# Attention with half of the key blocks of P transposed by DMAs, and the values three pairs behind the scores

**Profile.** How to read it: one execution, slowest core, us unless ns; L and a number is a source line. 1 busy time by engine, 2 the same in 40 slices (tenths; PEclk the granted TensorE clock), 3 DMA queues, 4 the chain that set the end, 5 groups by cost and what they waited for, 6 DMA issues and landing times.

```text
span 2854.1 us, 38177 instructions; the slowest of 8 cores (2847.6 to 2854.1 us)
## 1 busy us (share of the span) xinstructions
PE 2824.0 (99%) x13600; PEld 1300.4 (46%) x13600; DVE 1419.5 (50%) x2119; ACT 683.0 (24%) x1055; POOL 226.2 (8%) x432
## 2 busy tenths in 40 slices
PE   8999999999999999999999999999999999999998
PEld 3444444454444444444444444444444444444443
DVE  2333343457884444464444425885444464444414
ACT  2333333363331111111111203331111111111101
POOL 1000000100000000000000010000000000000000
PEclk9999999999999999999999999999999999999999
DMA  9330334764445555555555576445555555555554
GB/s 194 61 60 9 51 60 74 118 184 96 83 81 84 89 89 88 85 86 86 86 88 89 94 134 136 83 81 88 87 86 87 89 85 85 89 86 86 88 118 111
DMA packets 82278, 260.68 MB, mean 91 GB/s; under 512 B 18224, under 2 KB 18608, under 8 KB 81840
## 3 DMA queue, kind: packets, MB, share of 16 engines
q0 software_dynamic: 61632, 223.37, 46.9%
q1 hardware_dynamic: 17728, 26.23, 3.0%
q10 hardware_dynamic: 2736, 8.65, 1.0%
HBM read 466.88 MB, written 12.58 MB: 168 GB/s over the span
## 4 chain that ended last, share of the span: by engine, by line
PE 97%; DMA 2%; DVE 0%; issue 0%; ACT 0%; SPq 0%; DVEq 0%; POOLq 0%; ACTq 0%
PE ps L673 52%; PE ps L597 9%; PE ps L437 8%; PE ps L409 8%; PE ps L563 7%; PE ps L615 6%; PE ps L513 2%; PE ps L684 2%; PE pst L422 1%; PE ps L485 1%; DMA wb<-w3t 1%; DMA wkf<-wk 1%; PE ps L475 1%; DMA wb<-h1t 0%; PE pst L458 0%
## 5 line engine op out<-in xcount | busy, mean ns | idle before, releaser
L725 DVE TENSOR_TENSOR wadd<-wb 128x1536 bf16<-128x1536 bf16 x248 | 237.2, 957 | 704.7 <-PE ps L673 650.4
L673 PE MATMUL ps<-hid,wadd 128*128 128x512 bf16 x1984 | 509.1, 379 | 0.8 <-DVE wsub L726 0.8
L673 PE MATMUL ps<-fadd,wsub 128*128 128x512 bf16 x1984 | 468.7, 379 | 0.0
L673 PE MATMUL ps<-fsub,wb 128*128 128x512 bf16 x1984 | 468.7, 379 | 0.0
L673 PEld LDWEIGHTS ps<-hid,wadd 128*128 128x128 bf16 x1984 | 194.0, 98 | 235.1 <-issue 1.2
L673 PEld LDWEIGHTS ps<-fadd,wsub 128*128 128x128 bf16 x1984 | 194.1, 98 | 234.1
L673 PEld LDWEIGHTS ps<-fsub,wb 128*128 128x128 bf16 x1984 | 194.1, 98 | 234.1
L1127 ACT COPY tmp<-ps 128x512 f32<-128x512 f32 x62 | 36.3, 585 | 1009.8 <-PE ps L673 1009.8
L597 PE MATMUL ps<-x1fm,wb 128*128 128x512 bf16 x1152 | 253.5, 379 | 1.6 <-DVE y L901 1.6
L673 PE MATMUL ps<-fadd,wadd 128*128 128x512 bf16 x992 | 254.6, 379 | 0.0
L437 PE MATMUL ps<-rxk,ptb 128*128 128x512 bf16 x1088 | 246.6, 379 | 2.8 <-DVE oacc L880 2.8
(11 more groups left out here) (122 smaller groups left out, 2409.3 us busy)
## 6 DMA issues: line engine op xcount, KB each, us to landing
wb<-h1t POOLq DMA_DIRECT2D x128, 512.0 KB, 5.1
wb<-h2t POOLq DMA_DIRECT2D x128, 512.0 KB, 5.1
wb<-wblk POOLq DMA_DIRECT2D x64, 512.0 KB, 5.1
rxt<-xkt POOLq DMA_DIRECT2D x32, 512.0 KB, 13.1
rxk<-xk POOLq DMA_DIRECT2D x32, 512.0 KB, 13.5
wb<-w3t POOLq DMA_DIRECT2D x24, 512.0 KB, 5.5
xqt<-xqtok ACTq DMA_DIRECT2D x16, 512.0 KB, 3.5
out<-z SPq DMA_DIRECT2D x16, 512.0 KB, 2.7
```

The costliest lines, as they stand in the source:

```text
L673: x = e.matmul(ps[:, (n % 8) * 512:(n % 8 + 1) * 512], wf[:, wi, k, :], af[:, ai, 4 * q + k, :], start=(q == 0 and k == 0), stop=(q == 3 a ...
L725: e.tensor_add(out=self.wadd[hp % 2][:], in0=raw[:, 0:3], in1=raw[:, 1:4]).then_inc(s["wsum"], 1)
```

**Timings so far.**

| What | Value |
|---|---|
| Time, median of 3 runs | 2856.85 us (2855.61 to 2857.63) |
| Profiled execution | 2855.6 us |
| Its span, slowest core | 2854.1 us (cores: 2847.6 to 2854.1) |
| TensorE busy | 2824.0 us, 99% of the span |
| VectorE, ScalarE, GpSimd busy | 1419.5, 683.0, 226.2 us |
| Chain that ended last | PE 97%, DMA 2% |
| Scores L409, values L437, P's transposes L422 in the chain | 8%, 8%, 1% |
| Granted TensorE clock, mean | 0.999 on every core |

**Reference program.**

```python
def _layernorm(x, axis=-1, eps=1e-5):
    m = jnp.mean(x, axis=axis, keepdims=True)
    v = jnp.var(x, axis=axis, keepdims=True)
    return (x - m) / jnp.sqrt(v + eps)
...
        kv = x @ W.T
        K, V = (kv[..., :d], kv[..., d:])
        n = x.shape[-2]
        causal = jnp.tril(jnp.ones((n, n), dtype=bool))
        mask = jnp.where(causal, jnp.float32(0.0), -jnp.inf).astype(x.dtype)
        scores = jnp.einsum('bqd,bkd->bqk', x, K) + mask
        attn = jax.nn.softmax(scores, axis=-1)
        return x + jnp.einsum('bqk,bkd->bqd', attn, V)
...
        def _tlin(x, w, s):
            return jnp.einsum('bsi,oi->bso', x, w) * s
        h = jax.nn.silu(_tlin(x, w1_w, w1_s)) * _tlin(x, w2_w, w2_s)
        h = jax.nn.gelu(_tlin(h, h1_w, h1_s), approximate=False)
        h = jax.nn.gelu(_tlin(h, h2_w, h2_s), approximate=False)
        return _tlin(h, w3_w, w3_s)
...
    x = _layernorm(x + _L0_attn_ref(x, L0_attn_W), axis=-1)
    x = _layernorm(x + _L0_ffn_ref(x, L0_ffn_w1_w, L0_ffn_w1_s, L0_ffn_w2_w, L0_ffn_w2_s, L0_ffn_h1_w, L0_ffn_h1_s, L0_ffn_h2_w, L0_ffn_h2_s, L0_ffn_w3_w, L0_ffn_w3_s), axis=-1)
    return x
```

**Patch.** For every pair the upper half of the key blocks of P (four of eight, or two of four) is no longer transposed by TensorE but by DMA transposes from SBUF to SBUF, one for each block of 128 x 128, on SyncE's queue. TensorE's transposes and ScalarE's copy take the lower half alone. The product with x runs three pairs behind the scores instead of two. P and P transposed have four buffers each, instead of three and two; the new ones lie in space that the feed-forward part uses later. The product waits for the DMAs ahead of its first upper block.

```diff
--- before.py
+++ after.py
@@ -32,6 +32,14 @@
 UPD = [sum(not f for f in FIRST[:p]) for p in range(NPAIR + 1)]
 FIN = [sum(DIAG[:p]) for p in range(NPAIR + 1)]
 FINAL_PAIR = [p for p in range(NPAIR) if DIAG[p]]
+
+BLOCKS = [4 * h for h in HALVES]
+BY_DMA = [n // 2 for n in BLOCKS]
+
+NPB = 4
+LAG = 3
+
+PT_DMAS = [sum(BY_DMA[x] for x in range(p % NPB, p + 1, NPB)) for p in range(NPAIR)]
 
 
 
@@ -222,8 +230,9 @@
         self.fsub = at("fsub", RQ_O, [128, 2, 16, 512], BF16)
         self.z = at("z", RQ_O, [128, 8, 1024], F32)
 
-        self.psb = [at(f"psb{i}", C_O + 2 * i * KB1, [128, 1024], BF16) for i in range(3)]
-        self.ptb = [at(f"ptb{i}", C_O + (6 + 2 * i) * KB1, [128, 1024], BF16) for i in range(2)]
+        self.psb = [at(f"psb{i}", (C_O + 2 * i * KB1) if i < 3 else SUM_O, [128, 1024], BF16) for i in range(NPB)]
+        self.ptb = [at(f"ptb{i}", (C_O + 6 * KB1 if i < 2 else SUM_O - 2 * KB1) + 2 * i * KB1, [128, 1024], BF16)
+                    for i in range(NPB)]
         self.dm = at("dm", C_O + 10 * KB1, [128, 512], BF16)
         self.idf = at("idf", C_O + 11 * KB1, [128, 128], F32)
 
@@ -243,7 +252,7 @@
 
         names = (
             "small eps first0 first1 first2 first3 first4 first5 first6 first7 first_v first_a cast_id ld0 ld1 ld2 ld3 ld4 ld5 ld6 ld7 q_mm q_ev_a q_ev_v "
-            "s_mm t_mm o_mm rmax negm alpha expd pt_ev acc lsum linv norm "
+            "s_mm t_mm o_mm rmax negm alpha expd pt_ev pt_dma0 pt_dma1 pt_dma2 pt_dma3 acc lsum linv norm "
             "xq_ld0 xq_ld1 f_t f_pt f_mm f_y f_bn f_mv f_lnv f_rstd f_nb f_x1 xt_mm xt_ev rows_st late x1_ld "
             "up_mm ucopied ucomb usum xform silu gate fadd0 fsub0 fadd1 fsub1 wsum h_mm copied comb gelu dn_mm z_mul z_add z_bn z_mv z_lnv z_rstd z_nb z_last z_out store").split()
         self.s = {n: nc.alloc_semaphore(name=n) for n in names}
@@ -300,6 +309,15 @@
                 e.wait_ge(s[f"first{o - 3}"], 32)
             e.dma_start(out=self.xqf[o][:], in_=self.d_xq[0, o // 4][:, o % 4, :]).then_inc(s[f"first{o}"], 16)
             e.dma_start(out=self.wkf[o][:], in_=self.d_wk[o // 2][:, o % 2, :]).then_inc(s[f"first{o}"], 16)
+
+        for p in range(NPAIR):
+            e.wait_ge(s["expd"], p + 1)
+            if p >= NPB:
+                e.wait_ge(s["o_mm"], p - NPB + 1)
+            for q in range(BLOCKS[p] - BY_DMA[p], BLOCKS[p]):
+                e.dma_start(out=self.ptb[p % NPB][:, q * 128:(q + 1) * 128],
+                            in_=self.psb[p % NPB][:, q * 128:(q + 1) * 128],
+                            transpose=True).then_inc(s[f"pt_dma{p % NPB}"], 16)
 
         for m in range(NSLOT):
             e.wait_ge(s["f_x1"], m + 1)
@@ -418,9 +436,9 @@
         e.wait_ge(s["expd"], p + 1)
         if p >= 2:
             e.wait_ge(s["pt_ev"], p - 1)
-        for q in range(4 * HALVES[p]):
+        for q in range(BLOCKS[p] - BY_DMA[p]):
             i = e.transpose(self.pst[2 + p % 2][:, q * 128:(q + 1) * 128],
-                            self.psb[p % 3][:, q * 128:(q + 1) * 128], self.idb[:])
+                            self.psb[p % NPB][:, q * 128:(q + 1) * 128], self.idb[:])
         i.then_inc(s["t_mm"], 1)
 
     def values(self, e, p):
@@ -434,7 +452,9 @@
             self.wait_cast(e, ("xk", 2 * j + h, 1))
         for oh in range(2):
             for k in range(nk):
-                i = e.matmul(ps[:, (4 + oh) * 512:(5 + oh) * 512], self.ptb[p % 2][:, k * 128:(k + 1) * 128],
+                if oh == 0 and k == nk - BY_DMA[p]:
+                    e.wait_ge(s[f"pt_dma{p % NPB}"], 16 * PT_DMAS[p])
+                i = e.matmul(ps[:, (4 + oh) * 512:(5 + oh) * 512], self.ptb[p % NPB][:, k * 128:(k + 1) * 128],
                              self.rxk[(2 * j + k // 4) % 4][:, k % 4, oh * 512:(oh + 1) * 512],
                              start=(k == 0), stop=(k == nk - 1))
         i.then_inc(s["o_mm"], 1)
@@ -486,16 +506,16 @@
                                  self.xqb[:, qc, o, :], start=(o == 0), stop=(o == 7))
                 x.then_inc(s["q_mm"], 1)
 
-        for k in range(NPAIR + 2):
+        for k in range(NPAIR + LAG):
             if k < NPAIR:
                 self.scores(e, k)
             if 1 <= k <= NPAIR:
                 self.transposes(e, k - 1)
-            if k == NPAIR + 1:
+            if k == NPAIR + LAG - 1:
                 e.wait_ge(s["pt_ev"], NPAIR - 1)
                 self.px_transposes(e, 0)
-            if k >= 2:
-                self.values(e, k - 2)
+            if k >= LAG:
+                self.values(e, k - LAG)
 
         e.wait_ge(s["pt_ev"], NPAIR)
         for m in range(NSLOT):
@@ -866,8 +886,8 @@
                     e.wait_ge(s["rmax"], UPD[k] + 1)
                     e.tensor_scalar(out=self.col(NEGM_C + k), in0=nmt, scalar1=self.col(NEGM_C + PREV[k]),
                                     scalar2=None, op0=Alu.min).then_inc(s["negm"], 1)
-            if k >= 2:
-                p = k - 2
+            if k >= LAG:
+                p = k - LAG
                 j, m = PAIRS[p]
                 src = ps[:, 4 * 512:6 * 512]
                 e.wait_ge(s["o_mm"], p + 1)
@@ -1030,14 +1050,14 @@
                 e.wait_ge(s["q_mm"], qc * 8 + i + 1)
                 e.copy(out=self.qp[:, 4 * qc:4 * qc + 4, i, :],
                        in_=ps[:, i * 512:(i + 1) * 512].rearrange("p (a f) -> p a f", a=4)).then_inc(s["q_ev_a"], 1)
-        for k in range(NPAIR + 3):
+        for k in range(NPAIR + LAG + 1):
             if 1 <= k <= NPAIR:
                 p = k - 1
-                w = 512 * HALVES[p]
+                w = 128 * (BLOCKS[p] - BY_DMA[p])
                 e.wait_ge(s["t_mm"], p + 1)
-                if p >= 2:
-                    e.wait_ge(s["o_mm"], p - 1)
-                e.copy(out=self.ptb[p % 2][:, 0:w], in_=self.pst[2 + p % 2][:, 0:w]).then_inc(s["pt_ev"], 1)
+                if p >= NPB:
+                    e.wait_ge(s["o_mm"], p - NPB + 1)
+                e.copy(out=self.ptb[p % NPB][:, 0:w], in_=self.pst[2 + p % 2][:, 0:w]).then_inc(s["pt_ev"], 1)
             if k < NPAIR:
                 w = 512 * HALVES[k]
                 b0 = 2 * (k % 2)
@@ -1045,17 +1065,18 @@
                 if not FIRST[k]:
                     e.activation(out=self.col(ALPHA_C + k), in_=self.col(NEGM_C + PREV[k]), func=Act.Exp,
                                  scale=-1.0, bias=self.col(NEGM_C + k)).then_inc(s["alpha"], 1)
-                if k >= 3:
-                    e.wait_ge(s["t_mm"], k - 2)
-                e.activation(out=self.psb[k % 3][:, 0:w], in_=ps[:, b0 * 512:b0 * 512 + w], func=Act.Exp,
+                if k >= NPB:
+                    e.wait_ge(s["t_mm"], k - NPB + 1)
+                    e.wait_ge(s[f"pt_dma{k % NPB}"], 16 * PT_DMAS[k - NPB])
+                e.activation(out=self.psb[k % NPB][:, 0:w], in_=ps[:, b0 * 512:b0 * 512 + w], func=Act.Exp,
                              bias=self.col(NEGM_C + k), accum_out=self.col(RS_C + k)).then_inc(s["expd"], 1)
-            if k == NPAIR:
+            if k == NPAIR + LAG - 2:
                 self.load_rows(e, 0)
                 self.load_rows(e, 1)
-            if k == NPAIR + 1:
+            if k == NPAIR + LAG - 1:
                 self.px_copy(e, 0)
-            if k >= 3 and DIAG[k - 3]:
-                self.normalise(e, PAIRS[k - 3][1])
+            if k > LAG and DIAG[k - LAG - 1]:
+                self.normalise(e, PAIRS[k - LAG - 1][1])
         e.wait_ge(s["eps"], 2)
         for m in range(NSLOT + 2):
             if m + 1 < NSLOT:
```

**Estimate beforehand.** The prediction took TensorE to set the pace between 120 and 500 us, with no gaps. It summed 2856.9 - 15.0 + 3 = 2845 us, the 3 us for costs at the end, with a range of 2839 to 2864 us.

**Effect.** The edit hardly moved the run time (+0.43%).

With the change the kernel takes 2868.4 us, the median of three executions (2868.3 to 2869.3 us), against 2856.85 us before: the ratio is 1.0043, with a 95% interval of 1.0026 to 1.006. It is slower by about 12 us, where I had forecast 12 us faster.

A forecast was written before the change was run, and what follows sets the result against it.

The forecast's parts named there:

- The gain of 15.0 us: Attention rounds on TensorE: taking 272 of 544 transposes off it, 0.055 us each, all on the path, saves 15.0 us.
- The wait is hidden: Product with x: last transpose lands some 11 us after the exponential, values follow about 20 us after it, so no wait.
- Late loads or late transposes there may cost 0 to 5 us: Last key items, 500 to 600 us: transposes share DMA engines with loads of x, share already 0.75; cost 0 to 5 us.
- 0 to 3 us are lost: After the last exponential: some 8 us of TensorE work against 8 to 11 us of transfers, so 0 to 3 us lost.
- my strongest way to a slower time: SyncE's queue: transposes beside loads of x take 2.0 us each, 544 against 503 us; time about 2898 us; slower overall 0.18.

**Why the prediction was wrong.**

**The main cause.** The change gave half of the transposes of P to the DMAs, and these land late when they are issued among many of GpSimd's loads; the profile counts both over the same 16 DMA engines. Behind eight loads of 512 KB in a row and three more a transpose of P took up to 28.8 us from issue to landing, against 2.3 us in the median with no loads beside it. In full rounds the product with x comes to the first of these blocks about 19 us behind the exponential, and at the end, with no scores in front, 17.6 us behind it (570.1 - 552.5); the issues themselves take 5 us of that. Many loads are under way at just the two ends of attention: the first two key items' loads until about 100 us, and at 546 us the last four loads of x, four of the value weights and then three of the feed-forward weights. The product waited 22.2 us for transposes on the slowest core, and at both ends TensorE then went on at a lower clock. Three runs show it. With all DMA transposes taken out and the rest of the change kept, the kernel took 2857.8 us, where the change took 2868.4 us. With the three first and the five last pairs alone put back on TensorE it took 2845.4 us, 23 us less than the change and 0.9967 of the time before (0.9952 to 0.9982). With every DMA transpose kept and only the loads spread out in time it took 2851.7 us, where the kernel before took 2858.5 us on the same chip, and in two steps on the way the waits moved to wherever a row of eight loads had been put: one of 6.16 us ended at 485 us, 30 us behind such a row, and one of 5.56 us ended at 144 us, 31 us behind another.

**The gain of 15.0 us was right, as far as the rounds show it.** I had reckoned 272 transposes at 55 ns, all on the path. A round of a full pair fell from 7.36 to 7.13 us, four times 55 ns, and TensorE had no gap over most of the stage.

**"The wait is hidden" failed.** I put the last landing at about 11 us behind the exponential, from an issue of 1.2 to 1.5 us each and the median landing of 5.2 us of the 64 older transposes. The issue was right, 1.23 us in the median. The landing was not: at the end 25.08 us passed from issue to landing, where the product was ready for it after 13.8 us (570.1 - 556.3). The row that I read had 21.4 us as its greatest value, beside the 5.2, and a hidden wait must be judged by the landing in the worst stretch, not by the median.

**"Late loads or late transposes there may cost 0 to 5 us" and "0 to 3 us are lost" at the end were mis-sized.** I put 3 us for both into the sum. The stretch from the first late product to the output's transposes took 34.9 us, and 17.9 us with the loads moved away: 17.0 us. I had read the DMA share of 0.75 over 100 us, from 500 to 600 us. In shorter windows the kernel before has 0.98 from 550 to 560 us and 1.04 from 560 to 570 us:

```profile
560.00:570.00 10.00, 10.00 (x57) 4.88 (x55) 3.93 (x8) 3.46 (x6) 0.87 (x2) 1.00 1.04 152
```

A mean over a long window hid a full one.

**The start was not in the sum at all.** The first two key items' loads still filled the engines when the first transposes were issued (share 1.04 at 70 to 80 us, 1.06 at 80 to 90 us). The first two products with x and the scores between them, 8.9 us of work, took 19.8 us: 11.0 us more.

**The books close.** From the first scores to the last product with x the slowest core took 507.0 us before; less 15.0 it would be 492.0, and the slowest core after took 523.8 us: 31.8 us are lost. The start has 11.0 and the end 17.0, a single wait at 222 us 1.3, and the longer drain (waits for VectorE's running sum of 5.1 us instead of 2.8) 2.3 us, together 31.6 us. So the stage grew by 16.8 us. The profiled execution grew by 13.7 us (2855.6 to 2869.3 us), since the scores began 3.6 us earlier on the core that was slowest after than on the one that was slowest before; the medians differ by 11.6 us.

**The clock made it dearer.** Around the waits the granted clock was 0.75 from 100 to 110 us, and 0.63 and 0.68 in the two windows from 570 to 590 us, where the kernel before has 1.00. The twelve products that began at 99.67 us, after 3.85 us of waiting, took 104.74 - 99.67 = 5.07 us, 0.42 us each against 0.22 us: the lower of the two levels, 1.2 GHz. The twelve behind the wait of 11.41 us took 0.43 us each (5.13 us), but those behind the wait of 2.87 us still took 0.22 us, so not every wait costs this. The waits shown are 6.7 us of the 11.0 at the start and 14.3 us of the 17.0 at the end; most of the rest is this. The Trainium skill says in "TensorE: Matmul & The Clock Gate", section "What's actually happening", that an idle array falls to 1.2 GHz. The trace agrees, with the 0.42 us, for the waits of 3.85 and 11.41 us.

**The rivals.** That transposes from SBUF to SBUF are slow by themselves, at 2.0 us each, was my strongest way to a slower time, and it is not what happened: alone they land in 2.3 us, and their queue issues one in 1.23 us. That the end is bad because no scores are in front, whatever the loads, fell with the run that moved the loads: the wait of 11.4 us was gone with the same transposes in place. The order of the loads brings nothing by itself: the kernel before with that order took 2857.7 us in the one execution that counts, where it took 2855.7 to 2860.4 us without, and one of 2880.5 us.

**How far the cause is open.** That the loads delay the transposes is shown; how is only argued. The last transposes of two pairs that follow each other landed at about 564.3 us (the product went on at 564.43) and at 581.36 us, so the four of the later pair took about 17 us, 4.3 us each. A round of 7.13 us gives them 1.78 us each, so under full load they fall back by some 10 us in every round. By that a short row of loads would be outlasted where a long one is not, and the waits behind rows of four, none or up to 2.6 us, fit it. The 272 transposes added 43,520 packets, 160 each. The Trainium skill says in "DMA: Bandwidth & Descriptors", section "Queues, rings and completion order", that an engine goes round its queues packet by packet. By that rule, if the page means the packets that the profile counts, each of the 10 packets that a transpose has on each of 16 engines would wait for one of a load. A load's packet takes 0.35 us (46.6% of 16 engines over 2867.7 us, for 61,632 packets), which makes about 3.5 us for a transpose, an estimate close to the 4.3 us. No run here varied the size of the packets, or told a wait for the engines from one for the memory, so it stays an estimate.

**What to carry to other kernels.**

Work that is moved from an engine to the DMAs has a price in latency. Here it was set by what the DMAs did in the rounds where it ran, and no median showed it: look for full windows of 10 us and for rows of loads, above all where a stage begins or ends, and compare the greatest landing with the slack. Keep the engine's own path for those rounds, or hold loads back that nothing needs yet; they turned this loss of 0.4% into a gain of 0.35% (2845.4 against 2855.5 us) and of 0.2% (2851.7 against 2858.5 us). A wait on TensorE can cost more than its length: behind the waits of 3.85 and 11.41 us twelve products took about 2.5 us longer each time, and behind one of 2.87 us no longer than usual.

**What I had not expected of the hardware.**

- A DMA transpose of one 128 x 128 block took 2.2 to 28.8 us from issue to landing within one kernel, at a nearly constant issue of 1.23 us (median). Behind rows of four loads of 512 KB the greatest value was 12 to 15 us in the windows read. Behind rows of eight it was 17.1 to 22.0 us in the runs that moved the loads, and behind the eleven at the end of attention 28.8 us.
- One such transpose of 32 KB is 160 packets: 272 of them added 43,520 packets and 8.9 MB to the queue (17,728 packets before, 61,248 after), while all of GpSimd's loads, 223.37 MB, are 61,632 packets.
- GpSimd's loads barely noticed: those of x for the scores landed in 13.3 us against 13.1 us in the median, and in the full stretch at the end those of the value weights in 24.1 us against 23.0 us and those of the feed-forward weights in 28.6 us against 26.3 us. The delay fell on the transposes, whose packets are the small ones; that this is the reason is not shown.
